# A recurrence's maximum moved from ScalarE to GpSimd

## The edit

GpSimd, which already makes alpha by a minimum with 1, first writes the maximum of ratio and 1 into BE. ScalarE waits for that instead of the ratio, and takes the logarithm of BE without the relu ahead of it and without a bias of 1.

```diff
+    above_ready = sem("above_ready")
...
             pool.wait_ge(alpha0, n + 1)
             if n >= 2:
                 pool.wait_ge(a_scanned, n - 1)
+            pool.tensor_scalar(BE[h][:, :], Yt[h][:, :], 1.0, 0.0, OP.max, OP.max).then_inc(above_ready, 1)
             pool.tensor_scalar(AL[h][:, :], Yt[h][:, :], 1.0, 0.0, OP.min, OP.max).then_inc(alpha_ready, 1)
...
         def betas(n):
             h = n % 2
-            act.wait_ge(alpha0, n + 1)
-            if n >= 2:
-                act.wait_ge(a_scanned, n - 1)
-            act.activation(BE[h][:, :], Yt[h][:, :], AF.Relu, bias=neg1[:, 0:1]).then_inc(be_step, 1)
-            act.wait_ge(be_step, 2 * n + 1)
-            act.activation(BE[h][:, :], BE[h][:, :], AF.Ln, bias=ones1[:, 0:1]).then_inc(be_step, 1)
-            act.wait_ge(be_step, 2 * n + 2)
+            act.wait_ge(above_ready, n + 1)
+            act.activation(BE[h][:, :], BE[h][:, :], AF.Ln).then_inc(be_step, 1)
+            act.wait_ge(be_step, n + 1)
             act.activation(BE[h][:, :], BE[h][:, :], AF.Exp, scale=-1.0).then_inc(beta_ready, 1)
```

## The program it belongs to

```python
# x is first normalised; r, k, v are products of its time mixes
def step(carry, kv):
    a, bst = carry
    kt, vt = kv
    ...
    ww = bst + w
    p2 = jnp.maximum(ww, kt)
    e1b = jnp.exp(ww - p2)
    e2b = jnp.exp(kt - p2)
    a_new = e1b * a + e2b * vt
    b_new = p2 + jnp.log(e1b + e2b + EPS)
    return ((a_new, b_new), out)
_, outs = lax.scan(step, (a0, b0), (kT, vT))
rwkv = jax.nn.sigmoid(r) * wkv
# then a group norm, a product with W_o, and a gate from an
# FP4-quantised feed-forward layer: x + s * silu(ffn(xn))
```

## Baseline

| | |
|---|---|
| time, median of 3 (lowest to highest) | 949.04 us (943.58 to 954.0) |
| the profiled execution's own time | 942.74 us |
| span of its slowest core, the one in the profile | 941.7 us |
| VectorE busy | 812.7 us (86%) |
| TensorE busy | 712.8 us (76%) |
| ScalarE busy | 640.6 us (68%) |
| GpSimd busy | 265.3 us (28%) |
| one pass of the recurrence, 253.4 to 282.6 us: VectorE, ScalarE, TensorE, GpSimd busy | 26.35, 24.10, 22.15, 6.54 us of 29.20 |

### Profiler output for the unedited kernel

How to read it: one execution, slowest core, us unless ns; L and a number is a source line. 1 busy time by engine, 2 the same in 40 slices (tenths; PEclk the granted TensorE clock), 3 DMA queues, 4 the chain that set the end, 5 groups by cost and what they waited for, 6 DMA issues and landing times.

```text
span 941.7 us, 11046 instructions; the slowest of 8 cores (933.8 to 941.7 us)
## 1 busy us (share of the span) xinstructions
PE 712.8 (76%) x3206; PEld 325.9 (35%) x3266; DVE 812.7 (86%) x704; ACT 640.6 (68%) x559; POOL 265.3 (28%) x263
## 2 busy tenths in 40 slices
PE   0000368677887760989999999999999896599998
PEld 0000123223332320475444444444444342144443
DVE  5999999999889998999999999999999999483542
ACT  6986987898788985487777777787777654431111
POOL 3752011222112120012443444443443440111210
PEclk9999989888988885899999999999999998699999
DMA  8994548331233069595576757676767969989982
GB/s 205 180 259 133 132 115 153 34 34 14 20 34 34 1 191 210 168 277 127 161 209 168 212 152 187 176 196 163 211 168 187 251 182 307 282 179 327 312 285 101
DMA packets 215739, 158.64 MB, mean 168 GB/s; under 512 B 179824, under 2 KB 180592, under 8 KB 215680
## 3 DMA queue, kind: packets, MB, share of 16 engines
q1 hardware_dynamic: 178736, 110.39, 46.5%
q0 software_dynamic: 34640, 36.80, 17.1%
q10 hardware_dynamic: 2304, 10.75, 3.3%
HBM read 92.37 MB, written 36.70 MB: 137 GB/s over the span
## 4 chain that ended last, share of the span: by engine, by line
DVE 39%; issue 21%; ACT 16%; PE 11%; DMA 7%; SPq 5%; DVEq 1%; ACTq 0%; POOL 0%; POOLq 0%
DVE AM L1219 11%; DVE QO L1241 10%; PE P L1278 10%; DVE RA L1231 5%; SPq L288 2%; DVE At L702 2%; DVE kmax L360 2%; ACT BE L626 2%; ACT BE L624 2%; DMA s_d<-sR 2%; ACT RG L617 2%; SPq L989 1%; DMA xt<-x 1%; DVE SA L1225 1%; DMA XB<-wd 1%
## 5 line engine op out<-in xcount | busy, mean ns | idle before, releaser
L1105 PE MATMUL P<-wT,xqT 128*128 128x512 bf16 (+1 forms) x1510 | 309.6, 365 | 10.5 <-ACT sE L1151 5.1
L1105 PEld LDWEIGHTS P<-wT,xqT 128*128 128x128 bf16 x1536 | 151.0, 99 | 168.4 <-issue 25.2
L569 PE MATMUL P<-mix_k,wk 128*128 128x512 bf16 x249 | 71.5, 452 | 150.5 <-DVE mix_k L477 108.5
L1278 PE MATMUL P<-wdT,hqT 128*128 128x512 bf16 x690 | 159.6, 392 | 23.1 <-DMA hqT<-hqT_d 10.6
L1127 ACT ACTIVATE XB<-XB,big 128x2048 f32<-128x2048 uint16 (+2 forms) x56 | 110.5, 1974 | 69.3 <-DVE XB L1233 48.0
L1219 DVE TENSOR_REDUCE AM<-XB 128x128 f32<-128x2048 f32 (+2 forms) x56 | 125.5, 2241 | 11.7 <-DMA XB<-wd 11.7
L1233 DVE SCALAR_TENSOR_TENSOR XB<-XB,RA 128x2048 f32<-128x2048 f32 (+2 forms) x56 | 126.3, 2255 | 5.8
L1241 DVE SCALAR_TENSOR_TENSOR QO<-QU,SA 128x2048 bf16<-128x2048 bf16 (+2 forms) x56 | 125.8, 2247 | 0.7 <-ACT QU L1132 0.7
L1132 ACT ACTIVATE QU<-XB,nbig 128x2048 uint16<-128x2048 f32 (+2 forms) x56 | 110.4, 1972 | 8.2
L1044 POOL TENSOR_TENSOR XB<-GS,sE 128x768 f32<-128x768 f32 x44 | 79.9, 1816 | 119.5 <-DVE QO L1241 119.4
L1278 PEld LDWEIGHTS P<-wdT,hqT 128*128 128x128 bf16 x704 | 70.3, 100 | 112.4 <-issue 35.0
(11 more groups left out here) (121 smaller groups left out, 909.8 us busy)
## 6 DMA issues: line engine op xcount, KB each, us to landing
XB<-wg SPq DMA_DIRECT2D x22, 512.0 KB, 4.2
XB<-wu SPq DMA_DIRECT2D x22, 512.0 KB, 4.0
hqT_d<-HT POOLq DMA_DIRECT2D x44, 256.0 KB, 2.8
xt<-x SPq DMA_DIRECT2D x16, 512.0 KB, 9.1
s_d<-sR POOLq DMA_DIRECT2D x16, 512.0 KB, 6.9
XB<-wd SPq DMA_DIRECT2D x16, 512.0 KB, 4.6
xL<-x SPq DMA_DIRECT2D x32, 256.0 KB, 7.4
sL<-s_d POOLq DMA_DIRECT2D x32, 256.0 KB, 7.4
```

The costliest lines, as they stand in the source:

```text
L569: last = pe.matmul(ps[:, p_off + 512 * q:p_off + 512 * (q + 1)], wch[w][c % 2][:, 128 * j:128 * (j + 1)], mix[w][:, S * j + t_off + 512 * ...
L1105: last = pe.matmul(ps[:, 1024 * g + w * a:1024 * g + w * (a + 1)], xqT[:, D * (ti + a) + 128 * j:D * (ti + a) + 128 * (j + 1)], wT[n % 3][ ...
L1278: last = pe.matmul(bank(k), hqT[i][:, 128 * n:128 * (n + 1)], wdT[:, D * n + HF * q:D * n + HF * (q + 1)], start=(n == 0), stop=(n == NNC ...
```

## On the chip

Change in run time: +2.5%.

The kernel takes 972.7 us after the change (median of 3 runs, 971.97 to 972.84) against 949.04 us before: the ratio is 1.0249, with a 95% interval of 1.0158 to 1.034. It is slower by about 23.7 us; the interval leaves open whether by more than 2%. The prediction of 954 us, range 946 to 960 us, missed it.

A forecast was written before the change was run, and what follows sets the result against it. The prediction took the loop through VectorE and ScalarE's chain to beta to bound the recurrence. Eight passes, each 0.65 us longer, add 5.2 us to 949 us, giving 954 us, with a range of 946 to 960 us.

The forecast's parts named there:

- the cost of the new operation: First half of a pass: the maximum costs what AL's operation does, 2.87 us, ending at 257.71 us, 0.83 us after the scan.
- The hold by the scan: First half: GpSimd's operation takes 2.87 us while VectorE scans, against 1.03 us in the second half without a scan.
- The rest of the sum: From the first half's later logarithm to the pass: 0.65 us longer per pass, 5.2 us in eight passes.
- VectorE's product with beta in the first half: First half: this product moves from 258.70 to about 260.2 us, 1.5 us later.
- the wait of 0.98 us before the second product: Second half: VectorE's wait absorbs 0.98 us of its 1.5 us delay, leaving 0.5 us.
- ScalarE, 0.65 us late: Second half: ScalarE comes 1.8 us late but skips the relu; its table load begins 0.65 us later, setting the loop.
- VectorE behind ScalarE at two places in a pass: In the recurrence: VectorE, the busiest engine, stands twice behind ScalarE's chain relu, logarithm, exponential, which gives beta.
- The chance of 0.19 for slower by over 1%: In the recurrence: GpSimd's second operation holds VectorE up as well, making the kernel over 1% slower; chance 0.19.
- The rival that was named: First half: unheld maximum takes 1.03 us; second half loses the 0.98 us wait per pass; about 941 us; no separate chance.

## Afterwards

### Why the prediction was wrong

The main cause of the measured outcome: the new GpSimd operation, max and then max, takes 3.61 us where it starts with no scan beside it, while AL's operation, min and then max, takes 1.03 us from the same source and in the same shape. (AL holds alpha; the new operation writes into BE, from which ScalarE makes beta.) Both took 1.84 us longer beside VectorE's scan: 5.45 and 2.87 us. The new operation stands at the head of the path to beta, so its extra 2.58 us lengthened each of the eight passes of the recurrence. With the same maximum written as min with 3e38 and then max with 1, the kernel took 951.57 us against 946.83 us of the kernel before, where the change as made took 972.7 us against 949.04 us.

- **The step that failed** was the cost of the new operation. The prediction took it from AL's row ("an operation of the same shape") and expected the maximum to end where AL ended, 0.83 us after the scan. It ended 3.41 us after the scan, at 273.78 us against 270.37 us in the pass looked at, so ScalarE waited 5.77 us for it. The shape was the same; the operators were not, and in these runs they set the time.
- **The hold by the scan was right.** The prediction had the new operation slowed beside VectorE's scan as AL's is. GpSimd's operation is 1.84 us longer when it starts just behind VectorE's scan, for the quick pair (2.87 against 1.03 us), for the slow ones (5.45 against 3.61 us) and for a single operator (4.59 against 2.75 us). GPSIMD Engine Reference, 1. Specifications, in the Trainium skill says that GpSimd's interfaces to SBUF are shared with VectorE and that the two contend where a VectorE instruction has two inputs in SBUF. The traces agree: the scan reads two, and AL's 1.03 us stand beside a product that has one of its inputs in PSUM. Nor is it the scan alone: with the quick maximum, AL's operation began beside VectorE's ratio, which also reads two inputs in SBUF, and took 1.89 us.
- **The rest of the sum came out close, in part by luck.** The prediction had VectorE's product with beta in the first half come 1.5 us later, took the wait of 0.98 us before the second product off that, and let ScalarE, 0.65 us late, set the pass: 5.2 us in all. With the quick pair of operators the first product came 1.4 us later, a pass measured 0.58 us more, and the kernel 4.7 us by the medians, with a ratio of 1.0055. But VectorE began its second product without waiting for ScalarE, so ScalarE did not set the pass. What made VectorE later than the predicted 0.5 us was its scan of the numerators, 2.56 us and not 2.29 us beside AL's operation, a term that the sum did not have. This small loss stays even if the operation is as cheap as AL.
- **The wait of 0.98 us before the second product was used up,** as the prediction said, and it is all that the removed relu gave back. The prediction had VectorE behind ScalarE at two places in a pass; the trace before shows a wait for beta at the second alone. At the first it went from none to 3.91 us, and 3.91 - 0.98 = 2.93 us is what a pass lost by these two waits. Measured from one kmax reduction to the next, a pass lost 3.05 us, 24.4 us in eight, against 23.7 us in all.
- **The chance of 0.19 for slower by over 1%** rested on GpSimd's second operation holding VectorE up. The kernel did come out slower by over 1%, but not that way: the scan of the numerators kept its 2.29 us after the change, and with the quick pair the hold was 0.27 us. Neither the range nor the rivals had a slow form of the maximum in them, though the diff showed a pair of operators that no row had priced. The rival that was named, GpSimd not held by the scan and a kernel of 941 us, did not come about.
- For one-input elementwise work, GPSIMD Engine Reference, 4.1 Engine selection, in the Trainium skill has GpSimd at roughly line rate. The runs agree for min and then max only (1.03 us, against 1.21 to 1.28 us of VectorE's products of the same size, which have two inputs), and not for the nine other forms tried (2.75 to 3.62 us); the measurement decides here.

What stays open: why this one order is quick. The operators were varied with source, shape and values kept; what GpSimd's program does for each was not looked into. Nor was a kernel run in which no scan stands beside the new operation in the first half.

### What to carry to other kernels

Price a GpSimd operation from a row with the same operators in the same order, not only the same shape; if there is no such row, time the form first at a place with slack. A maximum with one constant can be written as min with a bound far away and then max, as here with 3e38, which brought 3.61 us back to 1.04 us; a minimum as min and then max with a bound below all values, as AL has it with 0. And before work is moved off an engine, look at what the engine gets in return on the path: here the removed relu of 1.15 us could give back no more than the 0.98 us a pass that VectorE waited for beta, while the new hand-over stood in the first half, where VectorE had not waited, and beside a scan.

### What the runs showed of the hardware that was not expected

GpSimd's operation on 128x1024 float32 with one operator or two, started with no scan beside it:

| operators, in order | us |
|---|---|
| min, max | 1.03 to 1.04 |
| max alone; min alone | 2.75; 2.76 |
| max, max; max, min; min, min | 3.61; 3.61 to 3.62; 3.61 |
| min, mult; mult, min; min, add; add, min | 3.62 |

A second operator adds 0.86 us to a single one, yet the pair min, max is 1.7 us quicker than one operator alone.

The hold goes both ways. VectorE's scan of the numerators in the first half takes 2.29 us in the kernels before and after, 2.56 us with the quick maximum and AL's operation beside its start, 3.10 us with the maximum as the only operator (AL's operation began just before it), and 3.04 to 3.07 us where the slow min, min pair stood at AL. So a GpSimd operation off the path can still lengthen one that is on it; with the slow AL this stayed hidden, since VectorE's later wait of 0.98 us took it up and a pass kept its 29.28 us.

How long each side is held follows from the start times. A GpSimd operation that began while a VectorE operation with two inputs in SBUF was running was longer by what was left of that one, less 0.1 to 0.2 us: 1.84 us longer with 2.04 us of a scan left, 1.32 with 1.51, and 0.86 with 0.98 us of the ratio left. VectorE's scan, begun 0.08 to 0.10 us after a GpSimd operation, was 0.81 and 0.78 us longer; begun 0.63 us after one, 0.27 us; and begun 2.81 us into the slow maximum of 3.61 us, not at all. So here GpSimd held the scan up until about 0.9 us after its own start (an estimate from these sums), and a slow form, with 3.61 us, not longer than one of 1.03 us.
